# Graph kernel, aggregate stage: one-hot matrices made by GpSimd, weighing spread over three engines

**Trace summary.** How to read it: one execution, slowest core, us unless ns; L and a number is a source line. 1 busy time by engine, 2 the same in 40 slices (tenths; PEclk the granted TensorE clock), 3 DMA queues, 4 the chain that set the end, 5 groups by cost and what they waited for, 6 DMA issues and landing times. The chain is left out here.

```text
span 6935.8 us, 87582 instructions
## 1 busy us (share of the span) xinstructions
PE 5115.6 (74%) x21563; PEld 3836.7 (55%) x21563; DVE 4743.8 (68%) x9034; ACT 3248.3 (47%) x8554; POOL 3902.9 (56%) x4181
## 2 busy tenths in 40 slices
PE   5975777888887776477777766768888888888780
PEld 2444556666666664255555533336777677777660
DVE  5985777777777777788888878884444444444447
ACT  2332444444444443477777744443343343343434
POOL 1102777777777775233333333337777777777770
PEclk9987887777777887799999978788888887888885
DMA  2214999999999997266666532224444444444444
GB/s 71 86 64 166 367 368 365 368 367 369 369 367 367 370 367 255 94 200 198 199 199 198 175 92 77 78 71 107 108 107 107 108 107 108 107 107 108 107 106 148
DMA packets 885940, 1335.73 MB, mean 193 GB/s; under 512 B 90317, under 2 KB 718715, under 8 KB 885223
## 3 DMA queue, kind: packets, MB, share of 16 engines
q0 software_dynamic: 221008, 683.55, 30.3%
q1 hardware_dynamic: 664537, 647.48, 28.8%
HBM read 1044.76 MB, written 285.91 MB: 192 GB/s over the span
## 5 line engine op out<-in xcount | busy, mean ns | idle before, releaser
L1305 POOL DMA_INDIRECT t_rows<-xj_rows,other x1664 | 1575.7, 947 | 523.1 <-issue 506.2
L721 POOL DMA_INDIRECT s_rows<-kv_rows,other x1664 | 1573.2, 945 | 507.3 <-issue 463.7
L1380 PE MATMUL ps_xsum<-t_rows,t_hot_att 128*128 128x256 f32 x3328 | 1106.9, 492 | 398.9 <-DVE node_tab L1351 390.1
L767 PE MATMUL ps_q<-node_tab,hot 128*128 x3328 | 1131.7, 500 | 0.0
L1380 PEld LDWEIGHTS ps_xsum<-t_rows,t_hot_att 128*128 128x128 f32 x3328 | 772.1, 243 | 549.1 <-issue 415.4
L1028 PE MATMUL ps_sum<-a_terms,a_hot 128*128 128x260 f32 x3328 | 830.2, 393 | 283.3 <-ACT a_terms L988 138.7
L732 ACT ACTIVATE apart<-apart,minus_p 128x1024 bf16<-128x1024 bf16 x416 | 477.5, 1148 | 1082.0 <-DMA apart<-what_rows 1082.0
L1351 DVE TENSOR_TENSOR node_tab<-node_tab,ps_xsum 128x256 f32 x1664 | 700.2, 421 | 359.9 <-issue 162.1
L988 ACT ACTIVATE a_terms<-a_terms,score 128x64 f32<-128x64 f32 x3328 | 839.5, 334 | 219.8 <-DMA a_terms<-v_edges 219.5
L747 DVE TENSOR_TENSOR s_rows<-s_rows,ps_rel 128x1024 f32<-128x1024 f32 x416 | 507.4, 1220 | 558.1 <-DMA s_rows<-kv_rows,other 491.2
L1028 PEld LDWEIGHTS ps_sum<-a_terms,a_hot 128*128 128x128 f32 x3328 | 600.0, 190 | 513.4 <-issue 430.2
(11 more groups left out here) (207 smaller groups left out, 6256.3 us busy)
## 6 DMA issues: line engine op xcount, KB each, us to landing
v_edges<-s_rows SPq DMA_DIRECT2D x416, 512.0 KB, 6.9
a_terms<-v_edges SPq DMA_DIRECT2D x416, 512.0 KB, 3.8
apart<-what_rows SPq DMA_DIRECT2D x416, 256.0 KB, 8.4
s_rows<-kv_rows,other POOLq DMA_INDIRECT x1664, 6.0
t_rows<-xj_rows,other POOLq DMA_INDIRECT x1664, 2.8
kv_rows<-kv_out POOLq DMA_DIRECT2D x97, 256.0 KB, 2.3
xj_rows<-n_xj SPq DMA_DIRECT2D x97, 130.0 KB, 2.2
x_in<-in_x SPq DMA_DIRECT2D x97, 128.0 KB, 2.0
```

Source lines behind the costliest of these rows:

```text
L721: pool.indirect_dma_start(out=rows[g % RING][:, k, :], out_offset=None, in_=t["kv_rows"], in_offset=bass.IndirectOffsetOnAxis(ap=t["other0 ...
L767: last = nc.tensor.matmul(ps_q[g % 2][:, k, :], hot[g % 2][:, 0, k, :], t["node_tab"][:, bass.ds(blocks[k] * AW, D)], start=True, stop=True)
L1305: pool.indirect_dma_start(out=rows[g % RING][:, k, :], out_offset=None, in_=t["xj_rows"], in_offset=bass.IndirectOffsetOnAxis(ap=t["other1 ...
L1380: last = nc.tensor.matmul(ps_sum[g % 2][:, k, :], hot_att[g % 2][:, k, :], rows[g % RING][:, k, 0:D], start=True, stop=True)
```

**Old kernel.**

| what | value |
| --- | --- |
| profiled execution's own time | 6937.44 us |
| span | 6935.8 us |
| first and last start of the stage's multiplications (L1028) | 2881.5 and 3984.5 us |
| from 3200 to 3600 us: PE, DVE, ACT, POOL busy | 300.62, 334.07, 318.23, 157.60 us of 400 |
| same stretch: granted TensorE clock, DMA share | 1.00, 0.64 |
| same stretch: mean of one addition (L1007, 260 columns) | 423 ns |
| same stretch: mean of one comparison (L997, 512 columns) | 684 ns |
| same stretch: mean of one weighing on ACT (L988, 64 columns) | 334 ns |
| transfer of V's rows (L962), issue to landing, median | 3.8 us |

**Reference program.**

```python
scores = jnp.einsum('ehd,ehd->eh', Q[dst], mod_k) / D ** 0.5
seg_max = jax.ops.segment_max(scores, dst, num_segments=N)
ex = jnp.exp(scores - seg_max[dst])
denom = jax.ops.segment_sum(ex, dst, num_segments=N)
w = ex / denom[dst]
agg = jax.ops.segment_sum(w[:, :, None] * V[src], dst, num_segments=N)
...
out = msgs.reshape(N, H * D) @ Wo + bo
```

**Change tried.** GpSimd, behind its weighing of group g, waits until group g - 4 is summed and makes the four one-hot matrices, each with one tensor_scalar of 128 columns. VectorE no longer makes them; it weighs two heads (128 columns) of the second step. ScalarE weighs six heads where it weighed eight; the other eight stay with GpSimd. TensorE waits for VectorE's weighing too.

```diff
         @block.gpsimd
...
                     .then_inc(pool_weighed, 1)
+                if g >= 4:
+                    pool.wait_ge(summed, g - 3)
+                for k in range(U):
+                    last = nc.gpsimd.tensor_scalar(hot[g % 4][:, k, :], t["iota"][:, :], t["local0"][:, g * U + k:g * U + k + 1], None,
+                                                   ALU.is_equal)
+                last.then_inc(hot_ready, 1)
...
                 for k in range(ACT_STEPS):
-                    for h in range(H):
+                    for h in range(H if k < ACT_STEPS - 1 else H // 2):
...
-            def encode(g):
-                if g >= 4:
-                    dve.wait_ge(summed, g - 3)
-                local = t["local0"][:, g * U:(g + 1) * U].unsqueeze(2).broadcast_to([P, U, P])
-                dve.tensor_tensor(hot[g % 4][:, :, :], t["iota"][:, :].unsqueeze(1).broadcast_to([P, U, P]), local, ALU.is_equal)\
-                    .then_inc(hot_ready, 1)
+            def weigh(g):
+                dve.wait_ge(rows_in[g % DEEP], 16 * (g // DEEP + 1))
+                at = (g * U + ACT_STEPS - 1) * H + H // 2
+                by_head = terms[g % DEEP][:, ACT_STEPS - 1, D // 2:D].rearrange("p (h d) -> p h d", d=DH)
+                dve.tensor_tensor(by_head, by_head, t["score"][:, at:at + H // 2].unsqueeze(2).broadcast_to([P, H // 2, DH]), ALU.mult)\
+                    .then_inc(dve_weighed, 1)
...
             for g in range(G):
-                encode(g)
+                weigh(g)
                 if g >= LAG:
                     add(g - LAG)
...
                 pe.wait_ge(pool_weighed, g + 1)
+                pe.wait_ge(dve_weighed, g + 1)
```

More of the change, by code:

```diff
@@ L952, in aggregate @@
         rows_in, act_weighed, pool_weighed = [sem(f"a_rows_in{u}") for u in range(DEEP)], sem("a_act_weighed"), sem("a_pool_weighed")
+        dve_weighed = sem("a_dve_weighed")
         hot_ready, summed, added = sem("a_hot_ready"), sem("a_summed"), sem("a_added")
```

**After the run.** The edit cost 4.2% of the run time.

The changed kernel takes 7227.64 us (median of 8 runs, 7220.18 to 7228.84) against 6937.79 us before (8 runs): a ratio of 1.0415, 95% interval 1.0403 to 1.0426. It is 290 us slower where 116 us less were forecast.

The account below looks back on a forecast made before the run. The prediction took VectorE (2.30 us a group) to bound the aggregate stage, with GpSimd its equal at 2.17 to 2.4; taking 2.36 us, 416 x (2.64 - 2.36) = 116 us less gave 6821 us, range 6780 to 6895.

Parts of the forecast that it names:

- 116 us less: Whole kernel: 416 groups at 2.36 us in place of 2.64 us, giving 6821 us.
- a GpSimd comparison of 128 columns at 0.28 us: Aggregate stage, GpSimd: each of four comparisons costs about 0.28 us, from the nearest one-source instruction's 282 ns.
- level with VectorE: Aggregate stage: GpSimd's 2.17 us a group, or 2.4 with gaps, stands as an equal beside VectorE's 2.30.
- a slower case: GpSimd's comparisons cost 417 ns each like a two-source instruction; cycle 2.82 us, 75 us more, 7012 us in all.
- the chance of 0.09 for slower: Whole kernel: chance 0.09 of slower, beside 0.88 of faster by over 0.2% and 0.03 of within 0.2%.
- 0.05 us between GpSimd's instructions: Aggregate stage, GpSimd: some 0.05 us between instructions, raising its load from 2.17 to 2.4 us a group.
- VectorE set the pace before: Aggregate stage before the change: VectorE's 2.64 us cycle has no wait in it, while TensorE idles 0.65 us.
- its new cycle: VectorE's aggregate cycle after the change: about 3 x 0.565 + 0.60 = 2.30 us.
- a gain of 141 us: Whole kernel if VectorE's bound alone counted: 416 x 0.34 = 141 us less.
- the estimated 0.29: VectorE's new weighing of 128 columns: 0.29 us, estimated from 684 ns for 512 columns and 423 ns for 260.
- TensorE and ScalarE would fit in: Aggregate stage: TensorE's 1.99 us fits into the 2.30 us cycle, and ScalarE has less to do.
- ScalarE's part coincidence: The profile's arrow from TensorE's idle time to ScalarE is coincidence: ScalarE waits for transfers that TensorE's progress releases.

**Why the prediction was wrong.**

**The step that failed: a GpSimd comparison of 128 columns at 0.28 us.** The forecast took that from another one-source instruction of GpSimd with 128 columns, gave GpSimd 1.05 + 4 x 0.28 = 2.17 to 2.4 us a group, and put it level with VectorE. The comparison takes 0.595 us, 0.576 from one to the next, so GpSimd needs 1.02 + 4 x 0.576 = 3.32 us. It is busy for all of the stretch from 3200 to 3600 us and all of TensorE's waits there end with its comparison. The forecast had described a slower case, with the comparison at the 0.417 us of a GpSimd instruction with two sources and 7012 us in all; both that price and the chance of 0.09 for slower were too low. Its 0.05 us between GpSimd's instructions is in no run: the comparisons follow each other 0.02 us sooner than they last.

**This is the main cause of the 290 us: GpSimd, with its weighing and four comparisons, needs 3.32 us a group where the whole kernel took 2.65 before.** With VectorE's weighing taken away and given back to ScalarE, so that VectorE only adds, the kernel still takes 7213 us, at 3.32 us a group. With two of GpSimd's four comparisons left out it takes 6833 us, and with three left out 6822 us; the kernel before took 6937 to 6948 us beside them. GpSimd's own work, with the comparisons added, thus moves the stage from 2.65 to 3.32 us a group: 416 x 0.67 = 279 of the 290 us.

**Where the 0.595 us go.** With one comparison of 512 columns in place of four of 128 (one run), it takes 1.53 us to the next instruction, which gives an estimated 2.5 ns a column and 0.26 us for each instruction; with a plain number in place of the column of scalars (one run) it takes 0.522 us, so the column costs 0.07 us. The Trainium skill, GPSIMD Engine Reference, section Engine selection, holds GpSimd to be about twice as slow as VectorE in elementwise work with two inputs and roughly at line rate with one. By this case's traces GpSimd's comparison, with one input and a column of scalars, is at 2.5 ns a column, where VectorE's instructions with two inputs (285 ns for 128 columns, 684 for 512) make 1.04. For this comparison the measurement decides, and it is far from line rate.

**That VectorE set the pace before was right, and its new cycle nearly so.** VectorE's own cycle was forecast at 2.30 us and a gain of 141 us, since the additions wait for each other and for their registers, whatever stands ahead of them. With two or three of GpSimd's four comparisons left out it measured 2.33 to 2.37 us, and the kernel gained 115 us. That this is nearly the 116 us of the forecast is partly luck, as the forecast had taken 2.36 us only to allow for GpSimd. The weighing measured 0.28 to 0.30 us there, for the estimated 0.29. That TensorE and ScalarE would fit in was right too: TensorE works 1.99 us of 2.33, and ScalarE is busy for 276 us of 400. Before, TensorE's idle time from 3200 to 3600 us ended with ScalarE for 52.4 us and with VectorE for 47.0; the forecast called ScalarE's part coincidence. With two comparisons left out it ended with ScalarE for 0.3 us and with VectorE for 62.3. No run lightens ScalarE alone, so the reading rests on VectorE's trace before, in which it waits for no other engine in that stretch. All of this counted for nothing as long as GpSimd needed 3.32.

**What the forecast left out: VectorE and GpSimd can hold each other up.** In the changed kernel VectorE's weighing takes 0.28 us up to about 3500 us of the span and 1.13 us afterwards, beside GpSimd's work. It hardly matters there, as GpSimd is the slower: with that weighing given back to ScalarE the kernel is 14 us faster. It matters where VectorE sets the pace. With the comparison alone back on VectorE and the rest of the change kept, the kernel took 7205 us and not the 7000 to 7030 expected: a comparison of VectorE that starts inside GpSimd's weighing ends 0.55 to 0.56 us behind it, and took 1.49 us in place of 0.68 where it started 0.11 us behind the weighing's start. The Trainium skill, SBUF — State Buffer, section Who interferes with whom, says that a VectorE instruction with two SBUF inputs contends with a GpSimd instruction that reads SBUF, and that this contention is an exclusive lock. The trace of that kernel agrees but for some 0.12 us: had the comparison stood still until GpSimd's weighing ended, it would have ended 0.68 us behind it, not 0.56. Why the weighing in the changed kernel lasts 1.13 us, nearly two of GpSimd's comparisons, isn't settled by these runs: it starts within the last 0.13 us of GpSimd's weighing in the short pattern too.

**What to carry to other kernels.**

Before work goes to an idle engine, its price there has to come from the same operation at the same width; a neighbour of another kind (0.28 us for 0.595) was wrong by a factor of two, and the engine had room for two such instructions, not for four. Work it out as a budget: the engine's load against the cycle of the one that sets the pace, 2.35 us here, and give the far side the chance that an unmeasured price deserves. On GpSimd count instructions as well as columns, and for VectorE instructions with two SBUF inputs look where in the cycle GpSimd works.

**What the runs showed of the hardware that was not expected.**

- GpSimd's comparison (tensor_scalar, is_equal, float32, 128 partitions): 0.595 us for 128 columns with a column of scalars, 0.522 with a number; 512 columns 1.53 us to the next instruction. One broadcast instruction of 512 columns took 1.53 us where four of 128 took 2.30.
- GpSimd's multiplication of 512 columns with two sources took 1.04 us, less than its comparison of 512 columns with one.
- VectorE's comparison, beside GpSimd's weighing, took up to 1.58 us for 0.68. GpSimd lost less: a comparison that starts with VectorE's weighing took 0.70 us in the mean for 0.595.
- A longer duration in GpSimd's rows is not always lost time. With the wide comparison its weighing is listed at 1.18 us for 1.04, but it overlaps the next row, and the cycle is 2.55 us as at the start of the stage, where the weighing is listed at 1.03.
- The same program shows both patterns of VectorE's weighing, 0.28 and 1.13 us, in one execution. VectorE's weighing starts 0.91 us behind GpSimd's in the rows of the first pattern and 0.98 us in those of the second. From 2900 to 3460 us of the span the cycle is 3.37 us in the mean, from 3564 to 4005 us 3.32.
